# Another engine issues the store of a group's counts of first destinations

**Trace summary.** How to read it: one execution, slowest core, us unless ns; L and a number is a source line. 1 busy time by engine, 2 the same in 40 slices (tenths; PEclk the granted TensorE clock), 3 DMA queues, 4 the chain that set the end, 5 groups by cost and what they waited for, 6 DMA issues and landing times.

```text
span 2511.1 us, 61856 instructions
## 1 busy us (share of the span) xinstructions
PE 2147.0 (85%) x19011; PEld 1707.5 (68%) x19012; DVE 1458.3 (58%) x4475; ACT 1301.4 (52%) x2672; POOL 1543.3 (61%) x1589
## 2 busy tenths in 40 slices
PE   3788988889889988899879788888988898889876
PEld 2777867667676766667435477777877787778764
DVE  7567666566666656655246365656665566556544
ACT  3456555455555555555136355555554555555545
POOL 4567766666666666666100477777777777777720
PEclk9998598998989899998989699999999999999999
DMA  9777777888878787887754344444444444444411
GB/s 210 208 205 213 213 234 213 236 236 237 243 227 246 228 237 223 251 232 223 221 112 149 114 131 133 130 132 131 134 132 128 132 133 134 130 129 134 132 42 48
DMA packets 355540, 437.93 MB, mean 174 GB/s; under 512 B 68013, under 2 KB 316940, under 8 KB 355142
## 3 DMA queue, kind: packets, MB, share of 16 engines
q1 hardware_dynamic: 191500, 190.18, 24.7%
q0 software_dynamic: 62992, 154.78, 24.0%
q10 hardware_dynamic: 100650, 88.02, 12.5%
HBM read 277.56 MB, written 155.23 MB: 172 GB/s over the span
## 4 chain that ended last, share of the span: by engine, by line
POOL 29%; DMA 27%; PE 15%; issue 12%; SPq 11%; ACT 3%; DVE 2%; DVEq 1%; ACTq 0%; POOLq 0%
POOL rows L698 29%; DMA counts_d<-block_sb 22%; PE ps L1007 6%; SPq L523 4%; SPq L536 3%; PE ps L952 3%; DMA firsts_d<-block_sb 2%; PE ps L965 1%; PE ps L1082 1%; ACT block_sb L728 1%; DMA inv_d<-acc_h 1%; DMA counts_d<-zeros_b 1%; SPq L538 1%; SPq L466 1%; ACT row L888 1%
## 5 line engine op out<-in xcount | busy, mean ns | idle before, releaser
L659 POOL DMA_INDIRECT x_sb<-in_x,src_i x783 | 770.1, 984 | 406.6 <-issue 197.6
L698 POOL DMA_INDIRECT rows<-p_d,src_i x784 | 757.5, 966 | 393.0 <-issue 236.6
L728 ACT ACTIVATE block_sb<-ps 117x348 f16<-117x348 f32 x1566 | 620.9, 460 | 558.7 <-PE ps L952 246.0
L952 PEld LDWEIGHTS ps<-low_hot,x_sb 128*117 128x117 bf16 x4698 | 438.7, 157 | 285.0 <-ACT block_sb L728 151.1
L1007 PE MATMUL ps<-cnt,m_parts 128*128 128x512 f16 (+3 forms) x2301 | 594.4, 379 | 20.4 <-DMA cnt<-firsts_d 14.9
L952 PE MATMUL ps<-low_hot,x_sb 128*117 128x116 bf16 x4698 | 486.2, 244 | 145.4 <-ACT block_sb L728 131.7
L1136 PE MATMUL ps<-W_sb,hid 128*128 128x128 f32 x3136 | 387.1, 277 | 0.0
L1408 DVE TENSOR_TENSOR acc<-acc,ps 128x26 f32 x783 | 111.1, 182 | 452.1 <-PE ps L967 240.5
L1136 PEld LDWEIGHTS ps<-W_sb,hid 128*128 128x128 f32 x3136 | 371.2, 194 | 0.0
L1616 DVE TENSOR_TENSOR pre<-ps,rows 128x1024 f32<-128x1024 f32 x196 | 240.0, 1224 | 178.6 <-DMA rows<-p_d,src_i 99.1
L965 PE MATMUL ps<-hot,x_sb 128*128 128x13 f32 x1566 | 318.8, 279 | 9.4 <-DVE acc L1408 7.4
(11 more groups left out here) (158 smaller groups left out, 1859.2 us busy)
## 6 DMA issues: line engine op xcount, KB each, us to landing
counts_d<-block_sb SPq DMA_DIRECT2D x783, 146.8 KB
cnt<-counts_d ACTq DMA_DIRECT2D x180, 384.0 KB
ea<-in_edge_t SPq DMA_DIRECT2D x196, 128.0 KB
rows<-p_d,src_i POOLq DMA_INDIRECT x784
x_sb<-in_x,src_i POOLq DMA_INDIRECT x783
firsts_d<-block_sb SPq DMA_DIRECT2D x261, 36.7 KB
cnt<-counts_d SPq DMA_DIRECT2D x24, 384.0 KB
counts_d<-zeros_b SPq DMA_DIRECT2D x5, 1566.0 KB
```

The costliest lines, as they stand in the source:

```text
L659: pool.indirect_dma_start(rows_a[n % RA][:, k, :], None, x, bass.IndirectOffsetOnAxis(src_i[:, c:c + 1].bitcast(U32), 0))\
L698: pool.indirect_dma_start(rows[g % RING][:, c % K, :], None, p_d, bass.IndirectOffsetOnAxis(src_i[:, c:c + 1].bitcast(U32), 0))\
L728: act.activation(block_sb[n % RB][0:ZC, k, h * HALF:(h + 1) * HALF], ps[0:ZC, i % 3, 0:HALF], ACT.Copy)\
L952: last = pe.matmul(ps[0:ZC, i % 3, at:at + TW], z[n % RZ][:, k, c * ZC:(c + 1) * ZC], low_hot[n % RH][:, k, :], start=True, stop=True)
```

**Timings so far.**

| what | value |
|---|---|
| time, median of three | 2501.58 us |
| profiled execution: its time, its span | 2512.97 us, 2511.1 us |
| mean granted TensorE clock | 0.924 of full |
| PE, ACT busy, whole span | 2147.0 us (85%), 1301.4 us (52%) |
| stretch 600 to 900 us: PE, ACT busy, DMA share | 270.61 us, 164.72 us, 0.82 |
| queue q1 (SyncE's), whole span | 190.18 MB, 24.7% of 16 engines |
| queue q10 (ScalarE's), whole span | 88.02 MB, 12.5% of 16 engines |
| count stores | 783 of 146.8 KB |
| stores of first counts | 261 of 36.7 KB |
| loads of `cnt` from `counts_d` by ScalarE | 180 of 384.0 KB |

**Reference program.**

```python
x = X @ W
m = jax.ops.segment_sum(x[nodes], hedges, num_segments=NUM_HYPEREDGES)   # nodes = src, hedges = dst
m = m * B_inv[:, None]
out = jax.ops.segment_sum(m[hedges], nodes, num_segments=N_NODES)
out = out * D_inv[:, None] + b
return jax.nn.softmax(out, axis=1)
...
h = jax.nn.relu(m_in @ W1 + b1)          # second layer, m_in = [x[src], edge_attr]
m = jax.nn.relu(h @ W2 + b2)
agg = jax.ops.segment_sum(m, dst, num_segments=x.shape[0])
```

**Modification.** The store to `firsts_d` leaves SyncE's block_rows and becomes a DMA that ScalarE issues after the last slice of a group, behind a wait until ScalarE's own six evictions of the group have ended. For the first group it also waits for the rows that are zeroed. The semaphore it raises, and all waits on it, are the same.

```diff
@@ block_rows (SyncE) @@
                     sp.dma_start(counts_d[bass.ds(row, ZB), :], block_sb[n % RB][0:ZB, k, :]).then_inc(block_out[k], 16)
-                at = (CA if n == 0 else n * KA) * NJ
-                sp.dma_start(firsts_d[at:at + KA * NJ, :].rearrange("(k j) c -> j k c", j=NJ), block_sb[n % RB][ZB:ZC, :, :])\
-                  .then_inc(firsts_out[n % RB], 16)
@@ ScalarE @@
+            def first_rows_of(n):
+
+                at = (CA if n == 0 else n * KA) * NJ
+                act.wait_ge(a_ev, 2 * KA * (n + 1))
+                if n == 0:
+                    act.wait_ge(rows_zero, 16 * (4 + KA))
+                act.dma_start(firsts_d[at:at + KA * NJ, :].rearrange("(k j) c -> j k c", j=NJ), block_sb[n % RB][ZB:ZC, :, :])\
+                   .then_inc(firsts_out[n % RB], 16)
+
@@ ScalarE, loop over groups @@
                     for i, l in turns[q]:
                         unit_rows(i, l)
+                if n < NA:
+                    first_rows_of(n)
                 for k in range(KS):
                     if n == means_slot(k) + 1:
                         first_part(k)
```

**Outcome.** About level: a run takes 0.26% less time than it did.

The change made the kernel faster by a quarter of a per cent: 2500.55 us against 2506.11 us (medians of 20 runs each), a ratio of 0.9974 with a 95% interval of 0.9961 to 0.9986, or about 6.5 us (the medians alone are 5.6 us apart). The 2506.11 us come from more runs of the kernel than the 2501.58 us from which the forecast starts. The ratio leaves out one run of each kernel that stood far above the others, 2626.3 us before and 3290.78 us after. On another chip, where the kernel before took 2521.93 us, twelve runs of the changed kernel gave a ratio of 0.998 (0.9964 to 0.9995).

What follows compares the result with a forecast made beforehand. The prediction took the first stage to be bounded mostly by landings of the count stores. From 2501.6 us it took 40 us for landings and SyncE's issue and added 18 us for ScalarE's: about 2479 us, 8 in 10 between 2440 and 2518.

Steps and rivals of the forecast that it cites:

- faster by over 1%: Outcome case for the whole kernel's time, given a chance of 0.45; within 1% had 0.37, slower by over 1% 0.18.
- What bounds the stage: the landings of the count stores: First stage, 65 to 1219 us: the chain of waits is mostly count-store landings, 44.3% of it from 100 to 1340 us.
- a little over half: First stage: part of the 51 and 24 us on the chain expected to come back, taken as 40 us.
- The 51 us of the first counts' landings on the chain: First stage, 100 to 1340 us: landings of the first counts' store, 4.1% of the 1240 us chain.
- the group's third count store lands nearly as late: First stage: behind the last first-counts landing, this store lands nearly as late, so not all the time comes back.
- from ahead of the next count store: SyncE's queue: 27 packets a group would no longer precede the next count store; part of what the change removes.
- SyncE's issue as 24 us of the chain: First stage: SyncE's issue of the first counts' store, 1.9% of the 1240 us chain; 261 issues of 0.344 us removed.
- ScalarE's issue, +18 us: First stage: 261 added issues on ScalarE, 90 us in all, on the path in about a fifth of the groups.
- The moved store queues behind loads of 384 KB, but is needed only three groups later: ScalarE's queue: the store waits behind loads, but is needed only 14 us later and issued earlier; no cost added.
- The strongest way to the other side, 2560 us: First stage: ScalarE's issue delays evictions, landings give nothing back, about 60 of 90 us paid; slower by over 1%: 0.18.
- the main sum: Whole kernel: 2501.6 us less 40 us regained plus 18 us for ScalarE's issues, about 2479 us.

**Why the prediction was wrong.**

The main cause of the small gain, 0.9974 of before or 6.5 us: the first stage is paced by SyncE's serial chain, in which each count store waits for the landing of its slice's store one group before. With that wait loosened by one group, at equal traffic and equal issues, the kernel took 2425.13 us in place of 2526.54 us. The change leaves this wait alone. It moves a store of 36.7 KB for each group to ScalarE's queue and takes SyncE's issue of it away, and only the second paid: 11 to 12 us, with 4 to 5 us of uncertainty. With a store of one packet put back on SyncE the changed kernel took 1.0022 of before (1.0011 to 1.0034), without it 0.9974; the two ratios were measured on different chips.

- *Direction.* A gain was forecast, and there was one, but of 6.5 us in place of 22 us; 2479 us was the forecast, 2500.55 us the time. The time lies in the range given, 2440 to 2518 us, and the case that was given the highest chance, faster by over 1%, did not come.
- *What bounds the stage: the landings of the count stores.* Right, and shown by the kernel in which two stores of a slice may be in flight: about 100 us faster. That the chain is "mostly" these landings says too much: they were its largest part, 44.3%. And the chain counts each from its issue on, 549 us, while SyncE stood only 138.4 us for them.
- *The term that failed: of the 75 us that the moved store's landings (51 us) and SyncE's issue of it (24 us) had on the chain, "a little over half" comes back, 40 us.* It was mis-sized: 11 to 12 us came back. The 51 us of the first counts' landings on the chain were taken as time that would largely go. With the store moved, they went to the count stores instead, whose landings rose from 44.3% to 53.9% of the stretch of 1240 us. The prediction had named this ("the group's third count store lands nearly as late") and still counted on half. Two measurements say why so little came back. SyncE's issues fell by 90 us, and its waiting for landings rose by 82 us. And the 36.7 KB for each group still run over the same DMA engines: with them cut to one packet, in ScalarE's queue, the kernel was 27 us faster than with them. Taking packets "from ahead of the next count store" brought no gain: with the bytes in ScalarE's queue and an issue kept on SyncE, the kernel took 1.0022 of before. Leaving the packets out did. The Trainium skill (DMA: Bandwidth & Descriptors, the section "Issuing engines are not separate DMA queues") states that transfers started by different engines run on the same 16 DMA engines and interleave, and that another issuer saves only the issuing sequencer's time. These runs agree: 11 to 12 us for SyncE's sequencer, and 27 us that came only when the bytes were left out.
- *SyncE's issue as 24 us of the chain.* About half of that, 11 to 12 us, measured with issues of 0.280 us in place of 0.344 us. Meanwhile SyncE's wait for the landing rose from 138.4 to 220.8 us.
- *ScalarE's issue, +18 us.* Mis-sized as well: the kernel before, with such an issue added, took 1.0006 of its time (0.9986 to 1.0027), within 7 us of nothing. In the kernel before, ScalarE stood 277 us for landings and 216.0 us for TensorE from 100 to 1340 us, which leaves the issue room. TensorE's wait for evictions went from 107.6 us before the change to 102.1 us after it.
- *The moved store queues behind loads of 384 KB, but is needed only three groups later.* That it is needed late enough is right: ScalarE waited 100.4 us for this store before the change, and not at all in the profile after it.
- *The strongest way to the other side, 2560 us.* It rested on TensorE being starved by ScalarE's issue, and the kernel with such an issue added, within 7 us of before, excludes it. Its other half, that the traffic is unchanged and the landings give nothing back, was what happened; it should have been in the main sum.

The two misses lay on opposite sides and partly cancelled: the gain was smaller by 28 to 29 us than forecast, and the cost was 0.2%, 5 to 6 us, in place of 18 us. This cost is what the changed kernel took above the kernel before with one packet put back on SyncE. Less the 11 to 12 us it makes the measured 6.5 us, which is the same difference read the other way and no second measurement. Whether the 0.2% belongs to the other queue or to ScalarE's issue is open, since the intervals of this kernel and of the one with ScalarE's issue alone (1.0011 to 1.0034 and 0.9986 to 1.0027) overlap.

**What to carry to other kernels.**

A landing's share of the chain of waits is no price: here 51 us of it left the chain and other landings took its place. If a transfer is moved to another queue and not left out, look for the transfer that lands next behind it, and count as gained only the issuing engine's time, and of that only the part that its waits don't take up again: here 11 to 12 us of 73 to 90. Where a store waits for the store before it, the wait itself is the thing to change (disjoint rows, a second one in flight: 100 us here), and next the bytes (27 us for 36.7 KB a group). An engine that often stands for landings may issue a small transfer for next to nothing: ScalarE's 261 issues cost at most 7 us here.

**What the runs showed of the hardware that was not expected.**

A load of three register values from SBUF took SyncE 1.544 us in the kernel before (median), five times as long as the issue of a count store, 0.304 us (ns min/median/max):

```profile
L523 SPq TENSOR_LOAD <-row_i x261: 873/1544/3317, 62.1 to 1208.0; - x131
```

Such a load, three issues of 0.304 us and one of 0.344 us make 2.8 us of SyncE's own work in a group of (1219.0 - 72.8) / 260 = 4.41 us, nearly two thirds of it, and more than half of that is the load of the row numbers.

The runs also show that a DMA share of 0.82 is no ceiling, as it was 0.86 with two stores in flight. Bytes cost time below that ceiling all the same: leaving out 35.3 KB of a group's 477.1 KB of stores (3 x 146.8 + 36.7) was worth 1% of the kernel's time, at a share of 0.81.
